# Edge tiles summed in PSUM in groups of 8, 4, 2 and 1, and the bias of Q and K folded into the projection

### What does this kernel compute?

```python
# x: 6250 x 256; src, dst: 100000 edges sorted by dst; edge_weight: 100000
def gnn(x, values, row, col):
    return segment_sum(values[:, None] * x[col], row, num_segments=N)
def mix(x, Wqkv, bqkv, Wproj, bproj, temperature):      # 8 heads of 32
    q, k, v = split(x @ Wqkv.T + bqkv)
    qn = q / max(norm(q), eps) * (scale * temperature)
    kn = k / max(norm(k), eps) * scale
    v1 = concat(ones, v); vN = v1 / N
    kv_mod = einsum("ni,nj,ne->ije", kn, kn, vN)        # per head: second moments of the keys
    kv, vsum = einsum("nd,ne->de", kn, vN), sum(vN, 0)
    y = 0.5 * einsum("ni,nj,ije->ne", qn, qn, kv_mod) + scale**2 * qn @ kv + scale**4 * vsum
    return (y[:, 1:] / y[:, :1]) @ Wproj.T + bproj
xn = layernorm(x)                                       # no gamma, no beta
x = x + gnn(xn, edge_weight, src, dst) + mix(xn, ...)
return x + ffn(layernorm(x))                            # 16 experts, top 2, layernorm
```

### What does the change do?

Edge tiles come in units of 8, 4, 2 or 1 tiles of the same bucket (4, 2 or 1 edges, or half of one). A unit stays in one half of PSUM and is added to acc once; the 184 edges of the key turns all lie in units of eight, and the half that a unit or a projection uses is worked out ahead. The table of tiles gets 4 x 49 classes in place of 2 x 49. The bias of Q and K is no longer added: the copy of the transposed xn adds 1 to every element, and every column of the weights is lowered by its mean and raised by b/256. ScalarE evacuates and squares Q and K straight from PSUM.

```diff
-PAIRED = (-(-E // P) - NBK + 1) // 2
+TILES = -(-E // P)
+OCTS, QUADS, PAIRED = (-(-(TILES - k * NBK) // (k + 1)) * (k + 1) // 2 for k in (7, 3, 1))
+assert OCTS % 4 == 0 and (QUADS - OCTS) % 2 == 0
...
-ENT = 2 * NBK
+ENT = 4 * NBK
...
+def unit_edges(e):
+
+    n = 4 if e < OCTS else 2 if e < QUADS else 1
+    first = e - (e - (0 if e < OCTS else OCTS)) % n
+    return range(first, first + n)
+
+
 def sums(what, i):
 
     if what == "proj":
         return min(2, NK - i)
+    if i != unit_edges(i)[-1]:
+        return 0
     return 1 if i < PAIRED else 2
+
+
+ADDS = [0]
+for each in ORDER:
+    ADDS.append(ADDS[-1] + sums(*each))
+
+
+def banks():
+
+    side, need, held, last, unit = {}, {}, [0, 0], 1, None
+    for p, (what, i) in enumerate(ORDER):
+        if what == "edge" and i != unit_edges(i)[0]:
+            side[what, i] = unit
+        else:
+            last = 1 - (last if unit is None else unit)
+            side[what, i] = last
+            need[what, i] = held[last]
+        held[side[what, i]] = ADDS[p + 1]
+        if what == "edge":
+            unit = None if sums(what, i) else side[what, i]
+    return side, need
+
+
+SIDE, OPEN = banks()
...
+            pool.wait_ge(s_csumS, 3)
+            pool.tensor_tensor(wshift[:, 0:2 * C], wshift[:, 0:2 * C], bqkv_b, ALU.add).then_inc(s_shift, 1)
+            pool.wait_ge(s_shift, 1)
+            for c in range(2):
+                pool.tensor_tensor(wqkv[:, c, :], wqkv[:, c, :], wshift, ALU.add).then_inc(s_wqkv, 1)
+                pool.wait_ge(s_wqkv, c + 1)
...
+            for i, (lo, hi) in enumerate(((0, 512), (512, 3 * C))):
+                act.wait_ge(s_csum, i + 1)
+                act.activation(wshift[:, lo:hi], ps_csum[:, 0:hi - lo], ACT.Copy, scale=-1.0 / C).then_inc(s_csumS, 1)
+            act.activation(bqkv_b, bqkv_b, ACT.Copy, scale=1.0 / C).then_inc(s_csumS, 1)
...
-                act.activation(xT[k], ps_xT.rearrange("p (c n) -> p c n", c=2), ACT.Copy).then_inc(s_xT, 1)
+                act.activation(xT[k], ps_xT.rearrange("p (c n) -> p c n", c=2), ACT.Identity, bias=ones[:, 0:1]).then_inc(s_xT, 1)
 
             def key_turn(s):
                 k = s % 2
                 if s >= SKIP:
                     offsets(2 * (s - SKIP) + 2)
-                act.wait_ge(s_bias, s + 2)
+                act.wait_ge(s_qkv, s + 1)
+                if s == 0:
+                    act.wait_ge(s_xnst, 16 * NU)
+                if s:
+                    act.wait_ge(s_ask, NORM_ASKS + s)
+                act.activation(sq, bqk[:, 0:2 * C], ACT.Square).then_inc(s_sq, 1)
+                if s:
+                    act.wait_ge(s_kd, s)
+                act.activation(qkvb, bqk[:, C:2 * C], ACT.Copy).then_inc(s_qk, 1)
+                act.activation(rows[:, s, :], bqk[:, 0:C], ACT.Copy).then_inc(s_qk, 1)
                 if s >= 2:
                     act.wait_ge(s_acc, s - 1)
                 act.activation(vb[k], bqk[:, 2 * C:3 * C], ACT.Copy).then_inc(s_vb, 1)
-                act.activation(sq[:, 0:C], rows[:, s, :], ACT.Square)
-                act.activation(sq[:, C:2 * C], qkvb, ACT.Square).then_inc(s_sq, 1)
                 answer(NORM_ASKS + s, nrm, ss[:, H:2 * H], ACT.Sqrt, scale=SCALE ** -2)
...
-                mark(v.tensor_tensor(sel13, fend.unsqueeze(1).broadcast_to(wide), colj.unsqueeze(2).broadcast_to(wide), ALU.is_gt))
-                mark(v.tensor_tensor(sel13b, fbeg.unsqueeze(1).broadcast_to(wide), colj.unsqueeze(2).broadcast_to(wide), ALU.is_gt))
-                join()
-                mark(v.tensor_reduce(bk13, sel13, AX.X, ALU.add))
-                link(v.tensor_tensor(sel13b, sel13, sel13b, ALU.subtract))
-                link(v.tensor_tensor(sel13b, sel13b, frow.unsqueeze(1).broadcast_to(wide), ALU.mult))
-                link(v.tensor_reduce(row13, sel13b, AX.X, ALU.add))
-                v.tensor_tensor(idxr[:], row13, rowj, ALU.add).then_inc(s_idxr, 1)
-                mark(v.tensor_scalar(late13, bk13, float(NBK), float(NBK), ALU.is_le, ALU.mult))
-                link(v.tensor_scalar(bk13, bk13, -1.0, float(ENT), ALU.mult, ALU.add))
-                link(v.tensor_tensor(bk13, bk13, late13, ALU.subtract))
+                join()
+                for g in range(NRB):
+                    mark(v.scalar_tensor_tensor(out=ohs[g % 2].rearrange("p t s -> p (t s)")[:, ENT * (g // 2):ENT * (g // 2 + 1)],
+                                                in0=fend, scalar=colj[:, g:g + 1], in1=fbeg, op0=ALU.is_gt, op1=ALU.mult,
+                                                accum_out=row13[:, g:g + 1]))
+                join()
+                link(v.tensor_scalar(pk13, row13, float(NBK * ROWS), None, ALU.add))
+                mark(v.tensor_scalar(bk13, pk13, 16, None, ALU.arith_shift_right))
+                link(v.tensor_scalar(pk13, pk13, ROWS - 1, None, ALU.bitwise_and))
+                v.tensor_tensor(idxr[:], pk13, rowj, ALU.add).then_inc(s_idxr, 1)
...
-            def collect_edge(t):
-
-                p = ORDER["edge", t // 2]
-                for j in range(sums("edge", t // 2)):
-                    bk = v.value_load(tileB[0:1, t + j:t + j + 1], min_val=0, max_val=NT - 1)
+            def collect_edge(e):
+
+                p = ORDER["edge", e]
+                for j in range(sums("edge", e)):
+                    bk = v.value_load(tileB[0:1, 2 * e + j:2 * e + j + 1], min_val=0, max_val=NT - 1)
                     mine = flat(acc[:, ds(bk, 1), :])
                     if j == 0:
                         v.wait_ge(s_pair, p + 1)
-                    v.wait_ge(s_add, ADDS[p] + j)
-                    v.tensor_tensor(mine, mine, ps_pair[p % 2][:, C * j:C * (j + 1)], ALU.add).then_inc(s_add, 1)
+                    if ADDS[p] + j:
+                        v.wait_ge(s_add, ADDS[p] + j)
+                    v.tensor_tensor(mine, mine, ps_pair[SIDE["edge", e]][:, C * j:C * (j + 1)], ALU.add).then_inc(s_add, 1)
 
             def collect_proj(i):
 
                 v.wait_ge(s_pair, p + 1)
                 for j in range(min(2, NK - i)):
                     v.wait_ge(s_add, ADDS[p] + j)
-                    v.tensor_tensor(tile(i + j), tile(i + j), ps_pair[p % 2][:, C * j:C * (j + 1)], ALU.add).then_inc(s_add, 1)
+                    v.tensor_tensor(tile(i + j), tile(i + j), ps_pair[SIDE["proj", i]][:, C * j:C * (j + 1)], ALU.add).then_inc(s_add, 1)
 
             def edge(e):
 
                 if e % 2 == 0:
                     weights(e // 2 + 2)
-                collect_edge(2 * e)
+                collect_edge(e)
...
-                def edges(a, b):
-                    if s >= SKIP:
-                        for i in range(a, b):
-                            edge(e + i)
-
-                v.wait_ge(s_qkv, s + 1)
-                if s:
-                    v.wait_ge(s_kk, s)
-                    v.wait_ge(s_sq, s)
-                if s == 0:
-                    v.wait_ge(s_xnst, 16 * NU)
-                mark(v.tensor_tensor(qrow(s), bqk[:, 0:C], bqkv_b[:, 0:C], ALU.add))
-                v.tensor_tensor(qkvb, bqk[:, C:2 * C], bqkv_b[:, C:2 * C], ALU.add).then_inc(s_bias, 1)
                 if s >= SKIP:
                     weights(e // 2 + 2)
                 v.wait_ge(s_sq, s + 1)
                 link(v.tensor_reduce(ss, sq.rearrange("p (g d) -> p g d", d=D), AX.X, ALU.add))
                 link(v.tensor_tensor(ss, ss, ssc, ALU.max))
                 v.sem_inc(s_ask, 1)
-                if s >= SKIP:
-                    collect_edge(2 * e)
                 v.wait_ge(s_act, NU + s + 1)
                 link(v.reciprocal(rn, nrm))
                 if s == NK - 1:
                     link(v.tensor_scalar(rn, rn, vmask, None, ALU.mult))
                 kh = qkvb.rearrange("p (h d) -> p h d", h=H)
+                v.wait_ge(s_qk, 2 * s + 1)
                 rk_ = rn.unsqueeze(2)
                 if s >= 2:
                     v.wait_ge(s_acc, s - 1)
                     v.wait_ge(s_bktT, 1)
                 for h in range(3):
                     shifted(k, h)
-                edges(1, 2)
+                if s > SKIP:
+                    collect_edge(e - 1)
                 for h in range(3, 6):
                     shifted(k, h)
-                edges(2, 3)
+                if s >= SKIP:
+                    weights(e // 2 + 3)
                 shifted(k, 6)
                 shifted(k, 7).then_inc(s_kk, 1)
-                edges(3, KE)
...
+                if i:
+                    pe.wait_ge(s_csumS, i)
+                for c in range(2):
+                    a = pe.matmul(ps_csum[:, 0:hi - lo], ones[:], wqkv[:, c, lo:hi], start=(c == 0), stop=(c == 1))
+                a.then_inc(s_csum, 1)
+            pe.wait_ge(s_csumS, 2)
...
-            def open_pair(p):
-
-                if p >= 2:
-                    pe.wait_ge(s_add, ADDS[p - 1])
-
             def edge(e):
 
-                p = ORDER["edge", e]
-                open_pair(p)
+                unit = unit_edges(e)
```

(78 more changed lines are left out.)

2 lines of the change are left out of this document (removed).

### Where does the old version spend its time?

One profiled execution on the slowest core, in us unless ns is written; L12 is line 12 of the kernel. 1 busy time (PEld: TensorE's weight loads), 2 busy tenths in 40 slices (PEclk: granted clock), 3 DMA queues, 4 the chain that ended last, 5 costly groups with the idle time before them and its releaser, 6 DMA issues.

```text
span 2422.7 us, 43343 instructions
## 1 busy us (share of the span) xinstructions
PE 1926.3 (80%) x11992; PEld 1291.7 (53%) x12040; DVE 1497.2 (62%) x3768; ACT 1103.9 (46%) x3168; POOL 1328.4 (55%) x1255
## 2 busy tenths in 40 slices
PE   5667666898988888788898888888655599999960
PEld 3445443555555544444444444444554598899960
DVE  8888887887888888444544444555443454433337
ACT  5646542433333333455455455544443244455544
POOL 1243356666666666666666666654355466544434
PEclk8788877999999999999999999999655799999985
DMA  6233012222323323233333323236444455555566
GB/s 197 98 117 97 22 32 61 88 88 85 88 88 89 88 86 89 85 90 96 92 96 92 95 89 94 90 88 80 154 163 159 119 100 101 98 104 104 104 154 240
DMA packets 150087, 248.22 MB, mean 102 GB/s; under 512 B 25312, under 2 KB 109410, under 8 KB 149922
## 3 DMA queue, kind: packets, MB, share of 16 engines
q0 software_dynamic: 64496, 144.32, 24.4%
q1 hardware_dynamic: 82466, 99.36, 13.1%
q10 hardware_dynamic: 2960, 2.57, 0.4%
HBM read 182.25 MB, written 63.91 MB: 102 GB/s over the span
## 4 chain that ended last, share of the span: by engine, by line
PE 49%; DVE 7%; issue 7%; another core or an unknown queue 5%; ACT 4%; DMA 2%; DVEq 1%; POOL 1%; SPq 0%; POOLq 0%; ACTq 0%
PE b L1892 10%; PE bqk L2173 7%; PE bank L2153 7%; PE bank L2029 4%; PE bqk L1945 3%; PE bqk L2040 3%; PE bank L1921 3%; PE b L1907 2%; DMA mid<-z_dram 1%; PE b L2143 1%; PE bank L2113 1%; PE b L1905 1%; DVE acc L1426 1%; ACT big L949 1%
## 5 line engine op out<-in xcount | busy, mean ns | idle before, releaser
L810 POOL DMA_INDIRECT big<-xn_dram,big x832 | 841.6, 1012 | 449.4 <-issue 219.2
L1892 PE MATMUL b<-big 128*128 128x256 f32 x1468 | 415.8, 410 | 27.4 <-issue 12.3
L1892 PEld LDWEIGHTS b<-big 128*128 128x128 f32 x1468 | 272.4, 200 | 202.2 <-issue 101.9
L1426 DVE TENSOR_TENSOR acc<-acc,b 128x256 f32 x465 | 193.0, 415 | 302.3 <-PE b L1892 178.0
L839 POOL DMA_INDIRECT sum_dram<-mid,idxy x113 | 175.5, 1553 | 228.4 <-ACT mid L1087 125.8
L949 ACT ACTIVATE big<-big 128x128 f32<-128x128 f32 x832 | 265.3, 401 | 39.5 <-issue 20.4
L2153 PEld LDWEIGHTS bank<-late,mid 128*128 128x128 f32 x1808 | 219.2, 193 | 9.1 <-issue 4.0
L2153 PE MATMUL bank<-late,mid 128*128 128x128 f32 x1808 | 222.6, 277 | 0.0
L2173 PE MATMUL bqk<-big,mid 128*128 x896 | 215.4, 383 | 0.0
L1013 ACT ACTIVATE big<-bank 128x512 f32<-128x512 f32 (+1 forms) x208 | 103.6, 577 | 215.7 <-issue 94.3
L2173 PEld LDWEIGHTS bqk<-big,mid 128*128 128x128 f32 x896 | 161.2, 190 | 20.2
(11 more groups left out here) (344 smaller groups left out, 3488.6 us busy)
## 6 DMA issues: line engine op xcount, KB each, us to landing
big<-w SPq DMA_DIRECT2D x32, 512.0 KB
mid<-z_dram SPq DMA_DIRECT2D x114, 130.0 KB
mid<-b SPq DMA_DIRECT2D x113, 128.0 KB
big<-xn_dram,big POOLq DMA_INDIRECT x832
sum_dram<-mid SPq DMA_DIRECT2D x19, 640.0 KB
big<-sum_dram SPq DMA_DIRECT2D x18, 640.0 KB, 12.9
acc<-x_pad SPq DMA_DIRECT2D x10, 640.0 KB, 6.4
xn_dram<-big SPq DMA_DIRECT2D x9, 640.0 KB
```

The source lines that it names most:

```text
L810: pool.indirect_dma_start(out=gx[t % GB], out_offset=None, in_=xn_dram, in_offset=bass.IndirectOffsetOnAxis(ap=dstA[:, t:t + 1], axis=0)). ...
L1426: v.tensor_tensor(mine, mine, ps_pair[p % 2][:, C * j:C * (j + 1)], ALU.add).then_inc(s_add, 1)
L1892: a = pe.matmul(ps_pair[p % 2][:, 0:C], wd[t % (2 * EB)], gx[t % GB], start=(j == 0), stop=(j == 1))
```

### What were the times without the change?

| | |
|---|---|
| time, median of 3 | 2218.06 us |
| span of the profiled execution | 2422.7 us |
| TensorE matmul busy | 1926.3 us (80%) |
| VectorE busy | 1497.2 us (62%) |
| ScalarE busy | 1103.9 us (46%) |
| GpSimd busy | 1328.4 us (55%) |
| mean granted TensorE clock | 0.884 of full |

### What was expected?

VectorE, through its handover to TensorE, was taken to set the key turn. About 48 us there plus 8 us in the query stage, less a little for the unprofiled run, made 52 us: 2166 us, 8 in 10 between 2142 and 2192.

### Did it help?

Faster: a run takes 2.3% less time than it did.

The kernel after the change takes 2166.24 us (median of 4, 2163.86 to 2168.86), beside 2218.44 us for the kernel before in the same runs: a ratio of 0.9766 with a 95% interval of 0.9754 to 0.9778, 52 us less. Its profiled execution spans 2167.1 us. The execution on the page before spans 2422.7 us, 200 us more than the timed runs, so the two can't be laid side by side stage by stage.

What follows compares the result with a forecast made beforehand.

Steps and rivals of the forecast that it cites:

- The prediction's bound of the key turn: Key turns: VectorE sets the turn, as TensorE's first moment matmul waits for the last shifted product; TensorE idle 1.5 us.
- the 2.1 us taken off VectorE: Key turns: VectorE loses two bias adds and three of four adds into acc, more than the 1.5 us wait.
- The saving per turn: Each of the 46 key turns with edge tiles gets 1.0 to 1.1 us shorter.
- The turn before: Key turn of the kernel before, eight gathers long: 12.1 us, from 330 gathers in 500 us.
- The turn after: Key turn after the change: 11.0 to 11.1 us, with eight gathers at 10.9 us against TensorE's 10.6.
- The 8 us in the query stage: Query stage: fewer adds (quads and pairs) shorten some waits for a free PSUM half, 8 us saved.
- The key part: The 46 key turns with edge tiles: 1.0 to 1.1 us saved in each, about 48 us.
- a deduction of 4 us: Whole kernel: a little taken off the saving because the unprofiled run is shorter than the profile, leaving 52 us.
- The set-up: Set-up: a column sum more, and 13 narrow record-table operations for a few wide ones; within 2 us either way.
- The way to the slower side: Key turns: ScalarE squares Q and K late, shifted products end 0.5 us later, 2240 us; slower given 0.04.

### Why was the prediction right, term by term?

The main cause: in the kernel before, TensorE waited in every key turn for the last of VectorE's eight products of K with itself, 35 waits with 50.9 us (26.1 + 24.8) in 400 us of key turns in a second profile, and GpSimd, which gathers the edge rows, stood still for some 20 us of the same 400. The change takes five instructions a turn off VectorE, and that wait has gone. GpSimd then works without a gap, and its eight gathers set the turn: 11.49 us before, 10.45 us after, in 46 turns. 52.0 us are saved before the query stage begins, against a measured gain of 52 us. Some 30 of them need only the end of the wait (the fold of the bias alone, with gathers as long as before, saved 29.5 us); the other 22 came because the gathers themselves became shorter, which the prediction did not have. So its mechanism was right as far as it went, and the closeness of its number is in good part luck.

- The prediction's bound of the key turn (TensorE idle, waiting for VectorE) was right, and so was the step that the 2.1 us taken off VectorE can't all be had, because another engine takes over. (2.1 us is the sum of the five instructions' lengths; VectorE's busy time fell by 1.6 us a turn, since its instructions overlap at their ends.) That GpSimd takes over was shown: with every eighth gather left out the turn fell to TensorE's own 9.97 us and the kernel took 36 us less, while with a moment matmul left out nothing changed.
- The saving per turn was put at 1.0 to 1.1 us and measured 1.04, but by two errors that cancel. The turn before was read as 12.1 us from an execution 200 us longer than the timed ones, with a granted TensorE clock of 0.95 in its key turns; in a profile of ordinary length (clock 1.00) it is 11.49. The turn after was put at 11.0 to 11.1 from gathers of 1.04 us and a gap of 0.32; it is 10.45, since the gathers of the kernel after are shorter (1.016 us). Worked on the second profile (gathers 1.06 us, gap 0.32), the same sum gives 11.0 us for eight gathers: 0.5 us off the turn at most, some 21 us in 46 turns. The kernel that only folds the bias and keeps units of two tiles is that case: gathers of 1.062 us, a turn of 10.94 us, 29.5 us saved.
- The 8 us in the query stage were wrong: from the first to the last select group it took 596.0 us before and 596.4 after. TensorE was busy for 395 of 400 us there before the change already. The first profile showed only 275 of 310 us, and that idle time was taken for something the change could reach.
- The key part was sized at 48 us and gave 52, from 46 us in 44 turn distances (506.6 to 460.4 us), some 2 us where the first key turns with edges begin, 2 us ahead of them and 2 us behind the last. So the query term, too large by 8, and a deduction of 4 us and a key part too small by 4 cancelled. The sum (2166 us against 2166.24) is closer than its parts.
- The set-up was put within 2 us either way. The first transpose of the key turns came 3.7 us later (336.6 to 340.2 us), but by the third turn the two kernels were level (358.4 and 358.1 us).
- The way to the slower side was ScalarE, late with the square of Q and K and with the norm. That delay came about: VectorE waits for the square and the norm for 77 us in 400 (33.0 + 44.2), where it waited 16.1 us for the norm before. It cost nothing that shows, as TensorE no longer waits for VectorE.

How the two halves of the change share the gain: with grouping alone nearly all of it stays (0.9779 against 0.9766, intervals that overlap), and the fold alone gives 29.5 of 52 us (0.9867). They overlap because either one lifts the wait and then meets GpSimd's pace. For the fold, the chain through the additions counts more than their length: two idle additions behind each projection cost 6 us, and making ScalarE's square wait for them another 11 us. Some 12 us of the fold's 29.5 are not explained by these two; the fold also puts the transposes of xn into another PSUM range and has them wait on V's evacuation, and neither was tried by itself.

From units of two tiles with the fold to units of eight there were 22 us more, though GpSimd was already without a gap in both. With the gap between gathers fixed at 0.30 us, only their length is left to give that: 1062 ns with units of two, 1016 with units of eight. It hangs on where in VectorE's products and weight operations the gathers begin: 110 began well inside one with units of two, 76 with units of eight, and each of these waited nearly to its end. Three additions that nobody waits for raised that number to 137 and took the gain away again (1085 ns, 26 us slower). Why fewer adds bring fewer such starts is not explained; it was only measured.

### What carries over to other kernels?

When work is taken off the engine that a handover waits for, work out the pace of every other engine in that turn: the gain ends at the next one, and a second cut of the same kind then adds little. Read a stage's idle time as reachable only if the profiled execution is about as long as the timed ones; if it isn't, profile the kernel again before sizing anything from it. A sum that comes out right is no evidence for its terms: check each against the trace. An engine that isn't on the chain can still lengthen the instructions of the one that is, so look at the mean time of one instruction, not only at who waits.

### What did the runs show of the hardware?

A gather (an indirect DMA issued by GpSimd) took under 1.0 us (mean 0.95) when VectorE was idle, reducing or adding from PSUM as it began, in all 275 such cases of three kernels (after, and with three idle additions or reductions a turn), and up to 1.4 us when it began during a shifted product with two SBUF inputs (mean 1126 ns in the kernel after, 1211 with three idle additions). Its issue gap stayed at 0.30 us. The Trainium skill, "GPSIMD Engine Reference", section "Specifications", says that GpSimd shares its SBUF interfaces with VectorE and is in contention with instructions that have two SBUF inputs or run in a 2-port mode. The trace agrees on the first: of the gathers that began in a product of the kernel after, 76 of 116 were slow. On the second it fits: with each product replaced by a one-input multiplication, which took 424 ns for 128x512 where the product took 689, gathers that began in it were slow in 60 of 105 cases; that it ran in a 2-port mode no view shows. (In that kernel the 4 gathers that began in an add from PSUM were slow too, 1.06 us; a multiplication began 0.19 us into each of them.) The Trainium skill, "VectorE: DVE Perf Modes", section "The perf-mode tier table", gives such a one-input fp32 operation on SBUF twice the rate of `tensor_tensor`, and no such rate to a reduction; here the multiplication was 1.6 times as fast, and the reduction of 128x512 took 687 ns and slowed no gather.

How long a gather is held follows from where it begins. In four kernels (after, units of two tiles with the fold, three idle additions, three idle reductions) all 452 gathers that began well inside a two-input product or weights operation ended later than 0.95 us by the time left in that operation less 0.12 to 0.13 us; all 173 that began within 0.03 us of its start were undisturbed. In the kernel after it was the VectorE instruction that took longer then: 0.72 us for a product or weights operation that started together with a gather, 0.68 to 0.69 otherwise. A reading that fits is that the gather needs something 0.13 us after its start which a two-input instruction, once under way, holds to its end. This also says why no gather in the weights operation was slow in the kernel after: all 38 began within 0.01 us of its start.

What remains open is how to keep the starts there; no run fixed them. The improvement that these runs point to, fewer or cheaper gathers, was not found in a form that keeps the result: 100000 edges fill 782 tiles, and the ends of 49 buckets can take 49 more of the 832.
